# Layer 1 slot reordered around its attention product, softmax chain in halves, unpacking spread

## What was changed

In layer 1's slot TensorE projects the next keys and values first, and multiplies probabilities by values last, after the scores. ScalarE computes the exponentials ahead of the copies of queries and keys, and signals after the first two heads as well as after all four; VectorE inverts the sums, and GpSimd normalises, in two halves. VectorE takes the maxima at the end of the slot, ahead of the low part of the output. The unpacking of the codes goes, in eight pieces, into the last two groups of layer 0's projections, with its scratch in other memory; one more group is unrolled on VectorE. The accumulator `wl` is cleared by GpSimd, and the first layer 0 slot copies the second queries ahead of its exponentials.

```diff
@@ scratch of the unpacking, placed above the residual rows
+        with ExitStack() as place:
+            unpacked = place.enter_context(nc.sbuf_tensor("unpacked", [P, C, D], i32))[:, :, :]
...
-        unpacked = at(40, "unpacked", [P, C, D], i32)[:, :, :]
@@ pool
             masked_bias(0, 0)
+            pool.wait_ge(vd_out, 16 * NG + 32 * EG)
+            pool.memset(wl[:, :, :], 0.0).then_inc(wl_done, 1)
...
-                    pool.wait_ge(recip1_done, i)
                     for half_p, done in ((0, norm1_first), (2, norm1_second)):
+                        pool.wait_ge(recip1_done, 2 * i - 1 + half_p // 2)
                         pool.tensor_tensor(p1[:, half_p:half_p + 2, :], p1[:, half_p:half_p + 2, :],
...
@@ act
                 if not (first and j == 0):
                     probabilities_copied(i)
+                if first and j == 0:
+                    queries_out(2)
                 exponentials(i + 1)
-                if not (last and j == BODY - 1):
+                if not (first and j == 0) and not (last and j == BODY - 1):
                     queries_out(i + 2)
...
                         act.wait_ge(kv1_ps, count)
+                        wait(act, kt1_lo_done, count - 1)
...
+                    if a == 1:
+                        last_op.then_inc(exp1_first, 1)
                 last_op.then_inc(exp1_done, 1)
...
+                if not (first and j == 0):
+                    exponentials1(i, (j - 1) % 2)
                 act.wait_ge(qt1_ps, i + 1)
                 nc.scalar.activation(qt_hi[:, :], Q1B[:, :], ACT.Copy).then_inc(qt1_hi_done, 1)
...
-                if not (first and j == 0):
-                    exponentials1(i, (j - 1) % 2)
@@ dve
+            UNPACK = {(SG - 2, 0): (0, "shift"), (SG - 2, 1): (0, "mask add"), (SG - 2, 2): (1, "shift"), (SG - 2, 3): (1, "mask add"),
+                      (SG - 1, 0): (2, "shift"), (SG - 1, 1): (2, "mask add"), (SG - 1, 2): (3, "shift"), (SG - 1, 3): (3, "mask add")}
...
+                unpack_part(s, 0)
                 quarter11(s, 1)
...
                 quarter22(s, 1)
+                unpack_part(s, 1)
                 quarter11(s, 2)
                 quarter21(s, 1)
                 quarter22(s, 2)
+                unpack_part(s, 2)
...
                 quarter22(s, 3)
+                unpack_part(s, 3)
...
-                if e == 0:
-                    quantising_constants()
-                    unpack(0, "shift")
-                if e == 1:
-                    unpack(2, "shift")
...
-                if e == 0:
-                    unpack(0, "mask add")
-                    unpack(1, "shift mask add")
-                if e == 1:
-                    unpack(2, "mask add")
-                    unpack(3, "shift mask add")
...
             projections(0)
-            with dve.Fori(1, SG - 1) as s:
+            with dve.Fori(1, SG - 2) as s:
                 projections(s)
+            projections(SG - 2)
             projections(SG - 1)
...
-                if first and j == 0:
-                    dve.wait_ge(vd_out, 16 * NG + 32 * EG)
-                    link(nc.vector.memset(wl[:, :, :], 0.0))
...
             def inverse_sums1(count):
-                dve.wait_ge(exp1_done, count)
-                nc.vector.reciprocal(rn1[:, :], sum1[:, :]).then_inc(recip1_done, 1)
+                for half_p, ready in ((0, exp1_first), (2, exp1_done)):
+                    dve.wait_ge(ready, count)
+                    nc.vector.reciprocal(rn1[:, half_p:half_p + 2], sum1[:, half_p:half_p + 2]).then_inc(recip1_done, 1)
...
                 if lag1:
-                    maxima1(i, (j - 1) % 2)
+                    inverse_sums1(i)
                 dve.wait_ge(qt1_hi_done, i + 1)
...
-                if lag1:
-                    inverse_sums1(i)
...
+                maxima1(i + 1, j % 2)
                 if lag1:
                     output1_lo(i)
@@ pe, layer 1 slot
             def keys_values(b, parity, count):
 
-                wait(pe, kt1_lo_done, count - 1)
+                wait(pe, kt1_lo_done, count - 2)
+                wait(pe, k1_scaled, count - 1)
...
+                if ahead:
...
+                    keys_values((j + 1) % B, other if j == BODY - 1 else own, i + 2)
                 pe.wait_ge(q1_copied, i + 1)
...
-                    keys_values((j + 1) % B, other if j == BODY - 1 else own, i + 2)
...
-                    attention_output1(i, (j - 1) % 4)
...
                 op.then_inc(s1_ps, 1)
+                if not (first and j < 1):
+                    if first and j == 1:
+                        pe.wait_ge(xt_lo_done, 3 * B)
+                    attention_output1(i, (j - 1) % 4)
```

More of the change, by code:

```diff
@@ L273, in build @@
         kd_out, vd_out = sems("kd_out vd_out")
+        (exp1_first,) = sems("exp1_first")
         kvc_in = sems("kvc_in_even kvc_in_odd")
@@ L480, in _ @@
                 slot(TL - 1, j)
-            sp.wait_ge(wl_done, C * 2 ** LO_BITS)
+            sp.wait_ge(wl_done, C * 2 ** LO_BITS + 1)
             sp.dma_start(fbias[:, :], ffn0_bias.to_broadcast([P, D])).then_inc(fbias_in, 16)
@@ L853, in context_projections @@
                 quarter12(e, 4)
+                part2(e, 5)
                 if e < EG - 1:
                     values_weight(SG + e + 1, EARLY, 2)
-                part2(e, 5)
                 if e == EG - 1:
@@ L1148, in _, with quantising_constants, unpack @@
             by_batch = mask_raw.rearrange("p (b k) -> p b k", b=B)
+            def quantising_constants():
+                dve.wait_ge(quant_in, 32)
+                dve.wait_ge(const_done, 1)
+                dve.wait_ge(qk_in, 16)
+                nc.vector.tensor_copy(codes[:, :], shifts[:, 0:2 ** LO_BITS])
+                nc.vector.tensor_tensor(kw[:, :], qk_w[:, 0:1], qk_w[:, 1:2], ALU.mult)
+                link(nc.vector.memset(idx, 0))
+            def unpack(plane, steps, packed=qw, scratch=unpacked, index=idx, link=link):
+                words = packed[:, plane, :].unsqueeze(2).to_broadcast([P, C * D // 32, 32])
+                bits = scratch.rearrange("p c (w s) -> p (c w) s", s=32)
+                flat = scratch.rearrange("p c n -> p (c n)")
+                codes8 = index.rearrange("p c n -> p (c n)")
+                if "shift" in steps:
+                    link(nc.vector.tensor_tensor(bits, words, shifts[:, :].unsqueeze(1).to_broadcast([P, C * D // 32, 32]),
+                                                 ALU.logical_shift_right))
+                if "mask" in steps:
+                    link(nc.vector.tensor_scalar(flat, flat, 1, None, ALU.bitwise_and))
+                if "add" in steps:
+                    link(nc.vector.scalar_tensor_tensor(out=codes8, in0=flat, scalar=float(1 << plane), in1=codes8,
+                                                        op0=ALU.mult, op1=ALU.add))
+            UNPACK = {(SG - 2, 0): (0, "shift"), (SG - 2, 1): (0, "mask add"), (SG - 2, 2): (1, "shift"), (SG - 2, 3): (1, "mask add"),
+                      (SG - 1, 0): (2, "shift"), (SG - 1, 1): (2, "mask add"), (SG - 1, 2): (3, "shift"), (SG - 1, 3): (3, "mask add")}
             def difference(d, one, other):
@@ L1206, in projections, with unpack_part @@
                 quarter22(s, 3)
+                unpack_part(s, 3)
+            def unpack_part(s, k):
+                if isinstance(s, int) and (s, k) in UNPACK:
+                    if (s, k) == (SG - 2, 0):
+                        quantising_constants()
+                    unpack(*UNPACK[s, k])
             def value_sums(v):
@@ L1256, in context_projections @@
                     row_stats(0, 3)
[L1258 to L1280, removed]
             def first_weight_lo(w):
@@ L1313, in dequantise @@
             def dequantise(code, c, count):
-                wait(dve, wl_done, count - 1)
+                dve.wait_ge(wl_done, count)
                 nc.vector.tensor_scalar(eq[:, :], idx[:, c, :], codes[:, bass.ds(code, 1)],
@@ L1675, in _ @@
             last_gate = tg[:, 3:4]
-            maxima1(U, (BODY - 1) % 2)
             feed_forward(3, last_gate, 0)
@@ L1977, in last_ffn @@
                 ffn(3, b, [(x_part, fw1, c) for c in range(C) for x_part in (xt_hi, xt_lo)])
-            pe.wait_ge(wl_done, C * 2 ** LO_BITS)
+            pe.wait_ge(wl_done, C * 2 ** LO_BITS + 1)
             for c in range(C):
@@ L2083, in slot1 @@
                 own, other = t % 2, (t + 1) % 2
+                if ahead:
+                    if j == BODY - 1:
+                        for piece in range(5):
+                            pe.wait_ge(w1_lo_done[piece], t + 1)
+                    if first:
+                        pe.wait_ge(xt_lo_done, 2 * B + j + 2 if j < BODY - 1 else 3 * B)
+                    keys_values((j + 1) % B, other if j == BODY - 1 else own, i + 2)
                 pe.wait_ge(q1_copied, i + 1)
@@ L2119, in slot1 @@
                     last_ffn(0)
-                if not (first and j < 1):
-                    if first and j == 1:
```

(10 more changed lines are left out.)

## What the kernel has to compute

```python
B, S, D, HEADS, KV_HEADS, HEAD_DIM = 8, 128, 512, 32, 8, 128

def _L1_xattn_ref(latents, context, Wq, Wk, Wv, Wo, q_norm_w, k_norm_w):
    kv = concatenate([context, latents], axis=1)          # 256 tokens
    q, k, v = latents @ Wq, kv @ Wk, kv @ Wv              # split into heads
    q, k = rms_norm(q, q_norm_w), rms_norm(k, k_norm_w)
    scores = einsum('bhgqd,bhkd->bhgqk', qg, k) / sqrt(HEAD_DIM)
    out = einsum('bhgqk,bhkd->bhgqd', softmax(scores), v)
    return out @ Wo

def dequant_kbit(qweight, lut, bit):                      # layer 0 feed-forward, bit = 4 or 8
    for p in range(bit):
        bits = (qweight[p][:, :, None] >> shifts & 1).reshape(O, I32 * 32)
        idx = idx | bits << p
    return take_along_axis(lut, idx, axis=1)

x = x + tanh(g_xattn[0]) * _L0_xattn_ref(_layernorm(x), ctx_4096, mask, ...)
x = x + tanh(g_ffn[0]) * _L0_ffn_ref(_layernorm(x), qweight, lut4, lut8, bias)
x = x + tanh(g_xattn[1]) * _L1_xattn_ref(_layernorm(x), ctx_4096, Wq, Wk, Wv, Wo, q_norm_w, k_norm_w)
x = x + tanh(g_ffn[1]) * _L1_ffn_ref(_layernorm(x), weight, bias)
```

## Baseline

| what | before |
| --- | --- |
| time, median of three runs | 1836.1 us (1835.57 to 1836.19) |
| profiled execution, its own time | 1833.84 us |
| its span | 1832.1 us |
| PE busy | 1718.6 us (94%) |
| DVE, ACT, POOL busy | 1222.6, 899.1, 544.2 us |
| one layer 1 slot, 1504.04 to 1516.67: PE, DVE, ACT, POOL busy | 11.66, 8.51, 7.05, 4.11 us |
| granted PE clock: 310 to 330, 350 to 370, 390 to 410 us | 1.00, 0.76, 0.83 |
| PE busy in the 20 us from 350 | 13.17 us |

### Its profile

How to read it: one execution, slowest core, us unless ns; L and a number is a source line. 1 busy time by engine, 2 the same in 40 slices (tenths; PEclk the granted TensorE clock), 3 DMA queues, 4 the chain that set the end, 5 groups by cost and what they waited for, 6 DMA issues and landing times.

```text
span 1832.1 us, 31485 instructions
## 1 busy us (share of the span) xinstructions
PE 1718.6 (94%) x10935; PEld 1532.7 (84%) x10935; DVE 1222.6 (67%) x2184; ACT 899.1 (49%) x2370; POOL 544.2 (30%) x534
## 2 busy tenths in 40 slices
PE   7999999788999999999987899999999999999998
PEld 6999999788999999999976788778788778778777
DVE  6444443676777777777768767677676767676676
ACT  4444433325444554444441555555555555555553
POOL 5222323002422222222224332332332333332343
PEclk9999999989999999999998999999999999999999
DMA  6434454344233333333230111111010101110001
GB/s 227 159 143 169 155 180 149 109 139 155 91 104 106 109 105 104 106 109 102 82 98 24 50 33 35 46 32 46 23 55 11 57 20 46 34 43 26 12 7 46
DMA packets 80590, 153.31 MB, mean 84 GB/s; under 512 B 6544, under 2 KB 58128, under 8 KB 76944
## 3 DMA queue, kind: packets, MB, share of 16 engines
q1 hardware_dynamic: 80528, 152.50, 24.7%
HBM read 108.43 MB, written 44.04 MB: 83 GB/s over the span
## 4 chain that ended last, share of the span: by engine, by line
PE 62%; issue 13%; POOL 10%; DVE 9%; ACT 4%; DMA 2%; SPq 0%; POOLq 0%; DVEq 0%; ACTq 0%
PE bank L1761 19%; PE bank L1713 11%; PE bank L1715 11%; PE bank L1714 11%; POOL p L681 6%; PE bank L1919 3%; PE bank L1876 3%; POOL q_r L550 2%; PE bank L2068 2%; ACT p L999 2%; PE bank L1864 1%; DVE q_ss L1563 1%; ACT q_sq L989 1%; DMA vraw<-wv 1%; PE bank L1967 1%
## 5 line engine op out<-in xcount | busy, mean ns | idle before, releaser
L681 POOL TENSOR_TENSOR p<-p,rn 128x512 f32<-128x512 f32 x128 | 130.9, 1044 | 242.6 <-DVE rn L1589 242.6
L1713 PE MATMUL bank<-w_hi,xt_hi 128*128 (+2 forms) x512 | 177.7, 347 | 2.0 <-issue 2.0
L622 POOL TENSOR_TENSOR pr<-pr,rn 128x512 f32<-128x512 f32 x64 | 66.6, 1041 | 372.8 <-DVE rn L1343 372.8
L1715 PE MATMUL bank<-w_hi,xt_lo 128*128 (+2 forms) x512 | 172.2, 336 | 0.0
L1714 PE MATMUL bank<-w_lo,xt_hi 128*128 (+2 forms) x512 | 171.3, 335 | 0.0
L1713 PE MATMUL bank<-xt_hi,w0q_hi 128*128 128x256 f32 x512 | 149.3, 292 | 0.0
L999 ACT ACTIVATE p<-bank,nb,q_r 128x256 f32<-128x256 f32 x256 | 141.1, 562 | 11.6 <-DVE nb L1585 4.8
L1714 PE MATMUL bank<-xt_lo,w0q_hi 128*128 128x256 f32 x512 | 143.9, 281 | 0.0
L1715 PE MATMUL bank<-xt_hi,w0q_lo 128*128 128x256 f32 x512 | 143.9, 281 | 0.0
L550 POOL TENSOR_TENSOR q_r<-q_ms,half 128x4 f32<-128x4 f32 x64 | 64.4, 1007 | 263.8 <-DVE q_ms L1565 263.8
L1761 PE MATMUL bank<-vw_hi,t_hi 128*128 128x256 f32 x384 | 112.0, 292 | 21.4 <-DVE vw_lo L1115 15.4
(11 more groups left out here) (227 smaller groups left out, 5633.6 us busy)
## 6 DMA issues: line engine op xcount, KB each, us to landing
stage<-w SPq DMA_DIRECT2D x35, 512.0 KB, 3.2
keys_of_layer<-kout SPq DMA_DIRECT2D x16, 1024.0 KB, 4.2
values_of_layer<-vout SPq DMA_DIRECT2D x16, 1024.0 KB, 4.8
kt<-keys_of_layer SPq DMA_DIRECT2D x64, 256.0 KB, 3.1
vs<-values_of_layer SPq DMA_DIRECT2D x64, 256.0 KB, 2.8
vraw<-wv SPq DMA_DIRECT2D x12, 1024.0 KB, 6.8
kraw<-wk SPq DMA_DIRECT2D x16, 512.0 KB, 5.3
stage0q<-w SPq DMA_DIRECT2D x16, 512.0 KB, 3.8
```

The costliest lines, as they stand in the source:

```text
L622: pool.tensor_tensor(by4(pr), by4(pr), rn[:, :].unsqueeze(2).to_broadcast([P, 4, P]), ALU.mult).then_inc(norm_done, 1)
L681: pool.tensor_tensor(p1[:, half_p:half_p + 2, :], p1[:, half_p:half_p + 2, :], rn1[:, half_p:half_p + 2].unsqueeze(2).to_broadcast([P, 2, ...
L1713: nc.tensor.matmul(out_ap, l_hi, r_hi, start=(c == 0), stop=False)
L1715: op = nc.tensor.matmul(out_ap, l_lo, r_hi, start=False, stop=(c == n - 1))
```

## On the chip

Faster: a run takes 4.7% less time than it did.

| what | before | after |
| --- | --- | --- |
| time, median | 1835.8 us (4 runs beside the new ones) | 1748.8 us (4 runs, 1747.4 to 1749.7) |
| ratio | | 0.9526, 95% interval 0.9509 to 0.9542 |
| span of the profiled execution | 1832.1 us | 1746.3 us |
| PE busy | 1718.6 us (94%) | 1695.1 us (97%) |
| first layer 0 scores start at | 443.4 us | 430.8 us |

The starts of stages divide the 85.8 us by which the span shrank. 12.6 us are gained before layer 0's first scores. Layer 0's slots and feed-forward part take 565.5 us in place of 564.6. Layer 1's slots gain 74.3 us (784.1 to 709.8 us), and the tail is as it was.

What follows compares the result with a forecast made beforehand. TensorE was taken to bound the kernel, with waits in layer 1 for GpSimd's normalisation. The sum was 1836 - 65 (layer 1 slots) - 12 (unpacking) - 1 (small moves) = 1758 us, range 1736 to 1788, faster with 0.95.

Steps and rivals of the forecast that it cites:

- The slot: Layer 1: the wait of about 1.25 us should go; 11.55 us a slot, 1.05 us gained times 62, about 65 us.
- the matmuls of a slot: Layer 1's slot of 12.63 us: issue to issue, it holds about 11.35 us of TensorE matmuls.
- 0.2 us a slot was allowed for VectorE: Layer 1: in four or five slots of eight, which also split weights, late query sums push the next maxima back.
- The attention product after the scores gives the softmax chain that much more cover, and the halves shorten it by about 1 us more: Layer 1's slot: 1.37 us of attention product between scores and transposes as cover; normalising after two exponentials saves about 1 us.
- The forecast's way to a slower kernel: Layer 1: VectorE's order forms a new loop, longer by 0.4 us a slot, 1848 us; slower had chance 0.03.
- The unpacking: Context projections: 15.4 us of waits for low weight parts become 1 to 3 us elsewhere; about 12 us back, clock included.
- the two small moves: Clearing the accumulator on GpSimd and copying queries earlier in the first layer 0 slot: 1 us at most.
- The clock in the context projections: Context projections: the clock falls to 0.76 where TensorE waits for low weight parts; its recovery is within the 12 us.

Runs made afterwards that it cites:

- the seven traces: Traces of the changed kernel and six variants, alike in everything ahead of layer 1's slot; gain before layer 0's first scores against the kernel before: 11.5 to 13.8 us.

## Afterwards

### Why the prediction was right in its sum, and where its steps missed

The change made the kernel 87 us faster: 1835.8 to 1748.8 us, ratio 0.9526 (0.9509 to 0.9542). The forecast was 1758 us, between 1736 and 1788.

**The main cause.** TensorE no longer waits for the softmax chain in layer 1's slots. Before, it waited 53.0 us in 126 waits for GpSimd to normalise the probabilities; after, 1.8 us in 2. The mean slot went from 12.45 to 11.27 us, which over 63 slots is 74.3 us. With layer 1's slot put back as it was and the rest of the change kept, the kernel took 1820.9 us, so that 72.1 us hang on the slot and 15.5 us on the rest. The recorded waits that went are 51 us, less than the 74.3 us, as a wait costs more here than is recorded for it: in the slot that the forecast read, TensorE stood idle 0.69 and 0.28 us, and the slot was about 1.3 us longer than its matmuls.

**The slot, forecast at 11.55 us for a gain of 65 us, took 11.27 us.** The mechanism was right and the sizes were off, in three places. First, the gain was taken from one slot of 12.63 us, but the mean slot of the kernel before was 12.45 us: against that, 11.55 us would have given only 0.90 us a slot, some 57 us. Second, the matmuls of a slot were put at 11.35 us, which still held the slow first matmul of each group behind a wait; without the waits the slot takes 0.08 us less. Third, 0.2 us a slot was allowed for VectorE, whose query sums would end late in the slots that split weights and push the maxima back. That did not happen. In eight slots in a row, from 1405 to 1495 us, of which five split weights ahead of the sums, the maxima start 0.7 us after the scores have ended in every one. What holds them back is the order and not a backlog: the query sums stand ahead of them, and VectorE waits 0.5 to 1.5 us for the squares that ScalarE makes. And the lag did not reach TensorE: in each of these slots the probabilities were ready 0.3 to 0.4 us before they were asked for, and from 1150 to 1650 us no wait of TensorE is recorded at all.

**"The attention product after the scores gives the softmax chain that much more cover, and the halves shorten it by about 1 us more": true, but only part of what the order does.** With the attention product put back ahead of the scores (and the output's low part ahead of the maxima, so that it isn't held up) the kernel took 1801.2 us, 52.4 us more. The wait it brought was chiefly not the one for the normalised probabilities but one for their low part on VectorE, behind the transposes: 21.3 us in 27 waits over about 41 slots. The late product leaves room on both sides of the transposes.

**Two steps were missing.** The prediction did not price the move of the key-value products to the front, nor that of the exponentials ahead of the copies. Both bear the gain. With the key-value products back behind the output projection the kernel took 1845.0 us: the projection then waits 0.8 us on average for the output's low part, which the late attention product has made late, and the key-value products wait for the keys' low part. With the exponentials back behind the copies, and the inversions behind the low parts of keys and weights, it took 1852.4 us, the exponentials started 4.3 us after the scores in place of 2.3 us, and TensorE waited 49.2 us for GpSimd in the stretch in which the kernel before waits 32.5 us. The forecast's way to a slower kernel was a new loop on VectorE, through maxima that come late, at 1848 us. These two variants land near that time, but by other waits; that loop is in none of the runs.

**How order and halves share the gain.** From 1820.9 us, the halves alone gave 41.8 us (1779.1 us), the order alone 51.1 us (1769.8 us with the normalisation whole), both together 72.1 us. Adding the two would have promised 92.9 us. A wait can be taken away only once, and what is left beyond it is slack.

**The unpacking, forecast at 12 us, and the two small moves, forecast at 1 us.** The trace shows 12.6 us gained before layer 0's first scores (11.5 to 13.8 us in the seven traces that share this part); the run with layer 1's slot put back measured 15.5 us for all of them, with an interval from 11.6 to 17.6 us. The size is right. The 1 us in layer 0 cannot be seen: from its first scores to layer 1 the kernel before takes 564.6 us, and the seven traces 563.4 to 566.9 us. What clearing the accumulator on GpSimd and the earlier copy of the queries are worth each was not measured by itself. The unpacking cost TensorE less than the 1 to 3 us allowed in its new place: from 235 to 312 us TensorE is busy for the whole 77.0 us in both kernels, while VectorE goes from 32.3 to 46.0 us. In the windows view after the change (us, then busy time and instructions of PE, PEld, DVE, ACT, POOL, then the granted PE clock, DMA share and GB/s):

```profile
235.00:312.00 77.00, 77.00 (x492) 69.80 (x491) 46.00 (x47) 32.15 (x46) 27.68 (x24) 1.00 0.42 156
```

**The clock in the context projections.** The granted clock was 0.76 of full speed from 350 to 370 us and 0.83 from 390 to 410 us, in stretches where TensorE was busy 13.2 and 15.3 of 20 us; full speed is its upper level of 2.4 GHz, and such a mean lies between it and the lower, 1.2 GHz. TensorE had issued nothing for 6.8 us before 365.59 us and for 6.5 us before 394.69 us, and from there on the matmuls that start 0.12 us apart at full clock start 0.21 us apart, for 4.5 and some 3 us. After the change the clock is 0.91 of full speed from 340 to 360 us and 1.00 from 360 to 400 us (below). It falls once more, to 0.83 from 400 to 410 us, after a wait of 2.7 us.

```profile
340.00:360.00 20.00, 16.22 (x125) 16.02 (x124) 8.83 (x11) 6.02 (x8) 0.00 (x0) 0.91 0.51 162
360.00:380.00 20.00, 19.75 (x166) 19.54 (x165) 10.52 (x13) 8.14 (x11) 0.00 (x0) 1.00 0.49 159
380.00:400.00 20.00, 19.75 (x166) 19.54 (x166) 14.24 (x28) 7.74 (x12) 2.05 (x2) 1.00 0.48 158
```

What is left at 350 us was there before as well and is not the unpacking's: VectorE waits for the next weights to arrive (3.4 us, ended by their DMA), and TensorE waits 3.8 us for their low part. Up to layer 0's first scores TensorE stands idle 19.4 us in place of 29.7 us, and is busy 411.4 us in place of 413.7 us with the same matmuls. So about 10.3 us of the 12.6 us are waits that went, and at most about 2.3 us are matmuls that ran at a higher clock. The waits went because the unpacking no longer stands in front of the low weight parts; no run moved the unpacking alone, so this is read from the traces and not shown by an experiment.

### What to carry to other kernels

When one engine bounds a software-pipelined slot and still waits, list for each product when its operands are ready and when the engine comes for them, and move independent work into the gap that is too short; then look at the gap it came from, as here the output's low part needed the key-value products as its new cover. Don't add up gains that pay off the same wait: measured alone the two ideas gave 51 and 42 us, together 72. A stream that waits in order should meet its waits in the order in which they end: the exponentials put behind two copies, with the inversions behind the low parts, turned a gain of 87 us into a loss of 16.

### What the runs showed of the hardware that was not expected

**Unpacking on VectorE stops GpSimd, and the other way round.** The unpacking now runs beside GpSimd's sums of weights. One such sum takes 0.74 us (the median of 15), but not when it meets an unpacking step. VectorE and GpSimd in the timeline after the change (two excerpts):

```profile
263.60 2.70 POOL L571 TENSOR_TENSOR kraw<-kraw 128x256 f32<-128x256 f32 x1 [20.59 <-DMA kraw<-wk]
...
281.13 0.74 POOL L571 TENSOR_TENSOR kraw<-kraw 128x256 f32<-128x256 f32 x1
```

```profile
263.41 2.29 DVE L1174 TENSOR_TENSOR unpacked<-qw,shifts 128x2048 int32<-128x2048 int32 x1
...
281.15 2.86 DVE L1174 TENSOR_TENSOR unpacked<-qw,shifts 128x2048 int32<-128x2048 int32 x1
```

At 263.60 GpSimd's sum starts while VectorE's shift runs, and ends 0.60 us after it: 2.70 us in place of 0.74. At 281.15 the shift comes 0.02 us after GpSimd's sum, and takes 2.86 us in place of 2.29. So in both excerpts the one that comes second stands still. It isn't the unpacking alone that does this: at 305.75 us a sum takes 1.27 us beside an ordinary subtraction of a low part on VectorE, which started at 305.74 and took 0.69 us. GpSimd's busy time from 235 to 312 us went from 20.9 to 27.7 us; TensorE didn't feel it there. The Trainium skill states this in "SBUF — State Buffer", section "Summary: rules for kernel authors": with two SBUF inputs on VectorE and a GpSimd operation that reads SBUF, the second to issue "fully blocks" until the first has finished. The trace agrees, in both directions.

**A wait can hide inside one row.** With the normalisation whole, 0.31 us a slot were lost and the view of waits showed 0.6 us in about 43 slots. The loss was in the duration of the eight transposes, 1.34 us in place of 1.03, as modelled ends of matmuls overlap a short wait between them. Starts of rows, and the mean slot between two fixed points, show what idle times leave out.
